# Two convolution layers: four x buffers at level 1, and another order of attention and border in the filter pass

### What is the reference?

```python
def att(f):                                   # per level
    ker = mlp(f[:, :16].mean((2, 3)))         # one 3x3 filter per image and channel
    o = conv13(f[:, :16], lk_filter) + conv3_depthwise(f[:, :16], ker)
    return conv1x1(concat([o, f[:, 16:]]), fus_w, fus_b)

feats = []
for i in range(4):                            # level i: mean over 2**i x 2**i pixels
    y = relu(conv3(pool(gn(x), 2**i), ds_w3[i], dilation=...))
    feats.append(conv1x1(y, ds_w1[i], ds_b1[i]))
x = x + conv1x1(sum(upsample(att(f)) for f in feats), fin_w, fin_b)     # layer 0
g = gn(x)
y3, y5 = conv3(g, w3) + b3, conv5(g, w5) + b5
out = x + (weighted sum of y5 and nine shifts of the zero-padded y3) + br   # layer 1
```

### What does the change do?

At level 1 each image but the first has four chunk buffers, two of them in `room`, whose weights are no longer needed then; the loads of chunks two places further on are issued earlier, `identity_weights` moves ahead of the chunks that overwrite `room`, and the second statistics product moves from the 14th to the 10th tile of the filter. In the filter pass ScalarE copies the border row and columns to `rows` and `cols` at the start of a period, `border` reads the copies, and VectorE's first add of attention moves from behind `border` to ahead of `outputs(i, 0)`.

```diff
-            cx, cy = part(room, 1920, ...), part(room, 1920 + half[2] * SIDE[2], ...)
+            cx, cy = part(room, 2048, ...), part(room, 2048 + half[2] * SIDE[2], ...)
@@ def chunk(i, c)
+                if not (isinstance(i, int) and i == 0) and c % 4 > 1:
+                    return part(room, (c % 4 - 2) * 8 * W, 8, W)
                 return xc[:, c % 2, :, :]
@@ def chunk_wait(eng, i, c)
-                    eng.wait_ge(xc_full[c % 2], 32 * (NX // 2 * i + c // 2 + 1))
+                    eng.wait_ge(xc_full[c % 4], 32 * (2 * i + c // 4 + 1))
@@ level 1, sync: def load(i, c)
-                        sp.wait_ge(bn_done, 2 * (NX * i + c + 1))
-                        sp.wait_ge(pl_done, NX * i + c + 1)
+                        back = 0 if isinstance(i, int) and i == 1 and c < 2 else 2
+                        sp.wait_ge(bn_done, 2 * (NX * i + c + 1 - back))
+                        sp.wait_ge(pl_done, NX * i + c + 1 - back)
@@ def turn(i, nxt, nxt2)
                         if nxt:
-                            load(i + 1, 2)
-                            load(i + 1, 3)
+                            load(i + 1, 4)
+                            load(i + 1, 5)
                         if not (isinstance(i, int) and i == 0):
                             store(i - 1)
                         if nxt:
-                            for c in range(4, NX):
-                                load(i + 1, c)
+                            load(i + 1, 6)
+                            load(i + 1, 7)
                         if nxt2:
-                            load(i + 2, 0)
-                            load(i + 2, 1)
+                            for c in range(4):
+                                load(i + 2, c)
@@ ahead of turn(0)
                     weights()
+                    sp.wait_ge(s_cp, 9)
+                    load(1, 2)
+                    load(1, 3)
@@ level 1, vector: def body
+                            if first and k == 0:
+                                identity_weights()
+                                split_w3(1)
                             if nxt:
                                 for c in prep_at(k):
                                     prep_chunk(i + 1, c)
-                            if first and k == 0:
-                                split_w3(1)
-                                identity_weights()
@@ level 1, tensor: def body
-                            between[14] = lambda: group_var_pe(pe, stats, i + 1, avg)
+                            between[10] = lambda: group_var_pe(pe, stats, i + 1, avg)
@@ filter pass, scalar
+                    def snapshot(s):
+                        act.wait_ge(x_keep, 2 * (s + 1))
+                        act.wait_ge(x_kept, 4 * (s + 1))
+                        act.wait_ge(e_st, 16 + 16 * s)
+                        act.activation(rows[:, :], rowr[:, :], ACT.Identity).then_inc(x_snap, 1)
+                        act.activation(cols[:, :, :], colr[:, :, :], ACT.Identity).then_inc(x_snap, 1)
                     def period(i, a, s, n):
                         if i is not None:
                             high(i, 8, isinstance(i, int) and i == 0)
+                        if s is not None:
+                            snapshot(s)
@@ filter pass, vector: def add_attention(a, c)
+                        if c == 0 and not (isinstance(a, int) and a == 0):
+                            dve.wait_ge(x_snap, 2 * a)
@@ def border(s)
-                        dve.wait_ge(x_keep, 2 * (s + 1))
-                        dve.wait_ge(x_kept, 4 * (s + 1))
+                        dve.wait_ge(x_snap, 2 * (s + 1))
@@ def period(i, a, s, n)
                             spread(s)
+                        if a is not None:
+                            add_attention(a, 0)
                         if i is not None:
                             outputs(i, 0)
...
                             border(s)
                         if a is not None:
-                            add_attention(a, 0)
                             add_attention(a, 1)
```

More of the change, by code:

```diff
@@ L375, in conv_kernel @@
             tile5 = tile5.rearrange("p a (b c) -> p a b c", c=P)
-            cx, cy = part(room, 1920, half[2], SIDE[2]), part(room, 1920 + half[2] * SIDE[2], half[2], SIDE[2])
+            cx, cy = part(room, 2048, half[2], SIDE[2]), part(room, 2048 + half[2] * SIDE[2], half[2], SIDE[2])
             s31 = part(pl1[:, :, :].rearrange("p a b -> p (a b)"), 0, 4, 3, C)
@@ L422, in chunk_wait @@
                     eng.wait_ge(x0_full[c - 2], 32)
-                elif isinstance(i, int) and i == 0 and c < 2:
-                    eng.wait_ge(xc_full[c], 64 + 32)
+                elif isinstance(i, int) and i == 0:
+                    eng.wait_ge(xc_full[c % 2], 64 if c > 5 else 32)
                 else:
-                    eng.wait_ge(xc_full[c % 2], 32 * (NX // 2 * i + c // 2 + 1))
+                    eng.wait_ge(xc_full[c % 4], 32 * (2 * i + c // 4 + 1))
             xq = x.rearrange("b c (p r a) w -> b c p r (a w)", r=2, a=2)
@@ L456, in conv_kernel @@
             ps_ch = ps_main[:, 0, :]
-            xc_full = [s1("xc_full0"), s1("xc_full1")]
+            xc_full = [s1(f"xc_full{k}") for k in range(4)]
             bn_done = s1("bn_done")
@@ L497, in _ @@
                     sp.sem_inc(pl_done, 2)
-                    for h in range(2):
+                    for h in (2, 3):
                         sp.sem_inc(xc_full[h], 64)
@@ L503, in load @@
                     def load(i, c):
-                        sp.wait_ge(bn_done, 2 * (NX * i + c + 1))
-                        sp.wait_ge(pl_done, NX * i + c + 1)
+                        back = 0 if isinstance(i, int) and i == 1 and c < 2 else 2
+                        sp.wait_ge(bn_done, 2 * (NX * i + c + 1 - back))
+                        sp.wait_ge(pl_done, NX * i + c + 1 - back)
                         for r in range(2):
-                            sp.dma_start(xc[r * C:r * C + C, c % 2, :, :].rearrange("p (a b) w -> p a (b w)", b=2),
-                                         xq[i, :, 4 * c:4 * c + 4, r, :]).then_inc(xc_full[c % 2], 16)
+                            sp.dma_start(chunk(i, c)[r * C:r * C + C, :, :].rearrange("p (a b) w -> p a (b w)", b=2),
+                                         xq[i, :, 4 * c:4 * c + 4, r, :]).then_inc(xc_full[c % 4], 16)
                     def load_first():
@@ L537, in weights_last @@
                         sp.wait_ge(p2_done, B)
+                        sp.wait_ge(bn_done, 4 + 2 * NX * B)
                         with nc.allow_non_contiguous_dma(reason="small weight layouts"):
@@ L2136, in conv_kernel @@
             colr = sb("colr", [P, 2, NPAIR], stack=st)
+            rows = sb("rows", [P, W], stack=st)
+            cols = sb("cols", [P, 2, NPAIR], stack=st)
             edge = sb("edge", [P, 256], stack=st)
@@ L2160, in conv_kernel @@
             xq_f = [sl("xq_f0"), sl("xq_f1")]
-            x_keep, x_kept, x_st = sl("x_keep"), sl("x_kept"), sl("x_st")
+            x_keep, x_kept, x_st, x_snap = sl("x_keep"), sl("x_kept"), sl("x_st"), sl("x_snap")
             stats = Steps(sl("stats"), GSTEPS + 2)
@@ L2522, in border @@
                         dve.wait_ge(m_ms, s + 1)
-                        dve.wait_ge(x_keep, 2 * (s + 1))
-                        dve.wait_ge(x_kept, 4 * (s + 1))
-                        stats.done(dve.tensor_scalar(colf[:, :, 1:1 + NPAIR], colr[:, :, :], ms[:, 0:1], ms[:, 1:2],
+                        dve.wait_ge(x_snap, 2 * (s + 1))
+                        stats.done(dve.tensor_scalar(colf[:, :, 1:1 + NPAIR], cols[:, :, :], ms[:, 0:1], ms[:, 1:2],
                                                      ALU.subtract, ALU.mult))
@@ L2528, in border @@
                             hp = par(r)
-                            ins = dve.tensor_scalar(rowf[hp, 2:2 + W], rowr[hp, :], ms[hp, 0:1], ms[hp, 1:2],
+                            ins = dve.tensor_scalar(rowf[hp, 2:2 + W], rows[hp, :], ms[hp, 0:1], ms[hp, 1:2],
                                                     ALU.subtract, ALU.mult)
```

### What does the profiler show before the change?

How to read it: one execution, slowest core, us unless ns; L and a number is a source line. 1 busy time by engine, 2 the same in 40 slices (tenths; PEclk the granted TensorE clock), 3 DMA queues, 4 the chain that set the end, 5 groups by cost and what they waited for, 6 DMA issues and landing times. The chain is left out here.

```text
span 2852.4 us, 37558 instructions
## 1 busy us (share of the span) xinstructions
PE 2475.2 (87%) x11638; PEld 1991.5 (70%) x11638; DVE 2142.0 (75%) x2823; ACT 1100.1 (39%) x1757; POOL 894.2 (31%) x824
## 2 busy tenths in 40 slices
PE   3878888789996999999995777777938999999998
PEld 3666766568885888888884666666726777777776
DVE  5545555644446988888887788888768999999998
ACT  1322222211004998989984222222113332332332
POOL 6655445132203444444446744444101000000000
PEclk9988999878887999999997888898958999999999
DMA  7333332200006777777772043333441333333332
GB/s 140 85 92 92 81 77 66 51 20 13 13 8 139 219 221 216 209 223 219 218 200 101 17 149 141 141 144 137 162 188 64 120 96 93 115 104 94 105 114 60
DMA packets 345087, 338.82 MB, mean 119 GB/s; under 512 B 57648, under 2 KB 308400, under 8 KB 331696
## 3 DMA queue, kind: packets, MB, share of 16 engines
q1 hardware_dynamic: 337056, 335.53, 40.5%
q10 hardware_dynamic: 7952, 2.30, 0.5%
HBM read 211.60 MB, written 122.62 MB: 117 GB/s over the span
## 5 line engine op out<-in xcount | busy, mean ns | idle before, releaser
L169 PE MATMUL ps_all<-vh,u_h 128*128 128x512 f32 x960 | 385.6, 402 | 29.9 <-DVE vl L2923 29.8
L171 PE MATMUL ps_all<-vh,u_l 128*128 128x512 f32 x960 | 383.3, 399 | 0.0
L170 PE MATMUL ps_all<-vl,u_h 128*128 128x512 f32 x960 | 382.9, 399 | 0.0
L2832 ACT ACTIVATE vh<-rt,gn 128x528 fp32r<-128x528 f32 x192 | 130.4, 727 | 448.2 <-DVE rt L2900 322.1
L169 PE MATMUL ps_all<-vh,t_h 128*128 128x512 f32 x576 | 231.5, 402 | 23.2 <-DVE vl L1976 22.7
L169 PEld LDWEIGHTS ps_all<-vh,u_h 128*128 128x128 f32 x960 | 180.8, 188 | 85.2 <-issue 39.1
L170 PE MATMUL ps_all<-vl,t_h 128*128 128x512 f32 x576 | 230.1, 400 | 0.0
L171 PE MATMUL ps_all<-vh,t_l 128*128 128x512 f32 x576 | 229.3, 398 | 0.0
L1815 POOL TENSOR_TENSOR zr<-zr,z 128x256 f32<-128x256 f32 x128 | 122.6, 978 | 338.6 <-DMA xr<-in_x 338.6
L171 PEld LDWEIGHTS ps_all<-vh,u_l 128*128 128x128 f32 x960 | 181.0, 189 | 46.2
L170 PEld LDWEIGHTS ps_all<-vl,u_h 128*128 128x128 f32 x960 | 181.2, 189 | 45.4
(11 more groups left out here) (404 smaller groups left out, 6651.2 us busy)
## 6 DMA issues: line engine op xcount, KB each, us to landing
xr<-in_x SPq DMA_DIRECT2D x128, 256.0 KB, 3.6
x_layer<-xr SPq DMA_DIRECT2D x64, 512.0 KB, 2.6
xq<-x_layer SPq DMA_DIRECT2D x32, 1024.0 KB, 4.9
x_layer<-xq SPq DMA_DIRECT2D x32, 1024.0 KB, 3.8
out<-ot SPq DMA_DIRECT2D x64, 512.0 KB, 5.2
xw<-in_x SPq DMA_DIRECT2D x112, 288.0 KB, 4.4
xc<-in_x SPq DMA_DIRECT2D x120, 256.0 KB, 3.9
xw<-x_layer SPq DMA_DIRECT2D x16, 1152.0 KB, 8.7
```

The lines of the kernel that those rows point to most:

```text
L169: pe.matmul(o, wh, xh, start=first, stop=False, skip_group_check=True)
L170: pe.matmul(o, wh, xl, start=False, stop=False, skip_group_check=True)
L171: return pe.matmul(o, wl, xh, start=False, stop=last, skip_group_check=True)
L2832: act.activation(vh[:, v % 2, n, :, :].rearrange("p a b -> p (a b)"), rt[:, n, :, :].rearrange("p a b -> p (a b)"), ACT.Identity, scale=gn ...
```

### How fast was the old version?

| | us |
|---|---|
| median of 3 runs (2853.14 to 2855.95) | 2853.21 |
| profiled execution | 2854.23 |
| its span | 2852.4 |
| TensorE (PE) busy | 2475.2 (87%) |
| VectorE (DVE) busy | 2142.0 (75%) |
| ScalarE (ACT) busy | 1100.1 (39%) |
| GpSimd (POOL) busy | 894.2 (31%) |

### What did the forecast say?

TensorE was taken to set the pace in both stages except where it waits; level 1 gives 51 us and the filter pass 42 us, so 93 us off 2853 makes 2760 us, range 2733 to 2802.

### Faster or slower?

Change in run time: -2.4%.

The change takes 2786.36 us (median of 4 runs, 2779.98 to 2788.04) against 2853.18 us before in the same series: ratio 0.9764, 95% interval 0.9742 to 0.9786, or 67 us less (61 to 74). The profiled execution took 2779.98 us, the lowest of the four, with a span of 2778.2 us; its span is 74.2 us shorter than that of before, and the stages share this as follows. The ends are read from the first and last start of three tiles: the last attention product of level 1, the first high part of attention in the filter pass, the last `edge`. So level 1 counts here to 559.2 us in the kernel before, where the last image's attention is done, and not to the 515 us named above.

The account below looks back on a forecast made before the run.

Parts of the forecast that it names:

- 6 us in each of seven periods, 42 us: Filter pass: the add moved ahead of the outputs cuts TensorE's wait of up to 15.5 us by 6 us a period.
- the wait would move to the border's rows: Filter pass: TensorE's border product then waits for rowf, 7 us later unless the weight sums leave GpSimd's stretch and shorten.
- whether the weight sums would shorten: Filter pass: slow weight sums (3.2 and 4.0 us) might leave the stretch GpSimd shares; otherwise rowf comes 7 us later.
- about 8 us an image in six images, 3 us in the first: Level 1: gain from shorter waits for the row sums and part of the lost clock coming back, 51 us in all.
- I leave 2 us of each wait of 9: Level 1: GpSimd's quad sums then come last, so 2 us of each 9 us TensorE wait for row sums stays.
- The clock that was to come back: Level 1: part of the clock lost after TensorE's gap returns, counted within the 8 us an image.
- The first image: Level 1: gains only 3 us, as its new loads wait for the identity weights.
- The way to a slower kernel: Seven adds delay next component and border 7 us each, GpSimd paces level 1: about 2860 us; chance of slower 0.03.
- ScalarE's two copies cost nothing: Filter pass: the two copies fall into ScalarE's wait for the outputs, so they add no time.

### Why was the prediction right on the total and wrong on level 1?

Forecast were 2760 us (2733 to 2802), 93 us less; measured were 2786.4 us, 67 us less. The direction and the range held. The forecast gain was over a third too large, and by the traces the excess lies at level 1. That the range held was in part luck: its upper end, 2802 us, was meant as what level 1 gives alone, and with the level 1 part alone the kernel took 2825.9 us.

The main cause of the measured gain is the filter pass, 517.0 to 468.1 us. There VectorE's first add of attention, which empties the PSUM that TensorE waits for, came behind the weight sums (`dsum` and `dynf`, from which the next image's filter weights are made) and behind the normalisation of the border. In five full periods TensorE's wait fell from 15.4 to 6.0 us a period and the period from 69.5 to 62.4 us. The forecast said 6 us in each of seven periods, 42 us; 49 us were measured. It also said that the wait would move to the border's rows, and it did (12.7 us in five periods); TensorE's new wait for the outputs that the add holds back (17.3 us) the forecast named only as a way to lose.

The forecast left open whether the weight sums would shorten, and that decided the size. Before, they ran while GpSimd took differences of the same image's features, and took 7.75 us in place of 2.11. In the new order GpSimd's two long operations fall on the statistics behind the add and on the copies of the border. Runs show both shares: with GpSimd held back until the add had begun and the old order of VectorE kept, the filter pass fell from 517.0 to 471.3 us (the sums gave 5.6 us of it a period, and two of the border's operations, also freed of GpSimd, 1.7 us); with the new order and GpSimd put back on the sums, it rose from 468.1 to 484.8 us; with the add moved ahead of the border alone and the sums left slow, it was 496.4 us. So the order under the overlap gives 28.8 us and the sums' freedom 16.7 us more, and without that freedom the forecast's 42 us would have been missed. The two are not additive with the 45.7 us that freedom alone gives in the old order, since they shorten the same way to TensorE. What the trace shows is an operation of VectorE with two inputs in SBUF that ends as GpSimd's does: before, the first sum ran from 1826.19 to 1829.38, and GpSimd's difference ended at 1828.97. The Trainium skill, page "SBUF — State Buffer", section "Who interferes with whom", says that such an operation contends with a GpSimd operation that reads SBUF and that the one that comes second blocks until the first is done; the trace agrees. The add, with one input in PSUM, was not held: in the kernel with GpSimd held back it took 4.02 us, from 1812.67 us on, with GpSimd's first long operation beside it from 1813.82 to 1816.70 us.

The step that failed is the first sum: "about 8 us an image in six images, 3 us in the first", 51 us. Measured were 25.9 us in the trace, and 30.6 us (24 to 35) as the time of the kernel with the level 1 part alone (2825.9 against 2856.5 us). The mechanism held: chunks no longer come late, and an image takes 58.0 us in place of 62.4 (mean of five). Three terms were mis-sized.

- "I leave 2 us of each wait of 9" became 4.2 us, in two waits behind each other: 2.45 us for the row sums, behind a chunk's statistics on VectorE, and 1.79 us for the low half of the ReLU output, behind the chunks' sums on GpSimd. With these last chunks put behind both, the waits fell to 0.58 and 1.37 us, an image to 54.6 us, and level 1 ended 18.0 us sooner. The forecast had named GpSimd as the one that comes last; it did not count a wait for it beside the one for VectorE.
- The clock that was to come back did not. TensorE's wait fell by 4.6 us an image (8.9 to 4.2) and the image by 4.4 us: behind 4.2 us of waiting the granted clock was 0.50 for 263 to 267 us and 0.86 for the next 4 us of work; before, behind the wait of 9 us, it was 0.61 for 4 us of work, and later 0.74 and 0.83.
- The first image gave nothing. Its features' second half started at about 85.7 us in both kernels: the new loads wait until VectorE has made the identity weights (the first is issued at 61.62 us), and GpSimd waited 6.7 us for chunk 2.

The way to a slower kernel, that the add would hold the next component back by 7 us and that GpSimd would pace level 1, came true in part: the hold was 3.5 us on average and 4.0 us at most, and GpSimd and VectorE left 4.2 us of wait. Neither came near the gain. That ScalarE's two copies cost nothing was right: they took about 0.3 us each, VectorE shows no wait for them, and behind the pair at 1766.56 us ScalarE still waited 2.4 us for the outputs.

### What carries over to other kernels?

When a wait on one producer is taken away, look for the next producer that the same instruction waits for, and place the work of both engines, not only of the one named: here 18 us lay in moving chunk work of two engines behind the last results that TensorE needed. And before a chain of operations on VectorE is reordered, check each that is slower than its like elsewhere against GpSimd's timeline: one wait on GpSimd gave as much in the filter pass (45.7 us) as moving the work on VectorE did (45.5 us against the level 1 part alone). No run joins the two: in the changed kernel two of the border's operations still take 1.27 and up to 1.67 us beside GpSimd, where they take 0.35 and 0.72 us without it.

### What did the runs show of the hardware that was not expected?

Two short waits cost TensorE its clock as one long one does: 2.45 and 1.79 us, with two one-column products between them, were followed by 4 us at 0.50, and with the waits cut to 0.57 and 1.38 us, by moving the last chunks of x behind both results, the granted clock was still 0.57 in the 4 us behind them, though full again after those:

```profile
250.00:254.00 4.00, 2.05 (x18) 1.76 (x17) 2.97 (x7) 2.27 (x5) 3.46 (x6) 1.00 0.49 133
254.00:258.00 4.00, 4.00 (x18) 3.29 (x17) 2.25 (x7) 2.18 (x6) 3.46 (x5) 0.57 0.60 165
258.00:262.00 4.00, 4.00 (x27) 3.40 (x26) 0.75 (x3) 1.19 (x1) 3.66 (x5) 1.00 0.93 221
```

A copy of one row for 64 partitions took 2.19 us beside a GpSimd operation, and 0.2 us without. In the six periods in which GpSimd's long operations meet this copy it took 0.72 to 2.76 us and ended each time 0.08 or 0.09 us behind one of them: such a small operation is held as long as GpSimd's lasts.
